# Unsplit buckets and the last normalisation step moved from VectorE to ScalarE in a four-layer graph network

**Profile.** One profiled execution on the slowest core, in us unless ns is written; L12 is line 12 of the kernel. 1 busy time (PEld: TensorE's weight loads), 2 busy tenths in 40 slices (PEclk: granted clock), 3 DMA queues, 4 the chain that ended last, 5 costly groups with the idle time before them and its releaser, 6 DMA issues. The chain is left out here.

```text
span 1829.9 us, 43572 instructions
## 1 busy us (share of the span) xinstructions
PE 1443.3 (79%) x12367; PEld 1312.5 (72%) x12367; DVE 1358.2 (74%) x2872; ACT 944.8 (52%) x1850; POOL 542.4 (30%) x576
## 2 busy tenths in 40 slices
PE   0079976999999983699999999869999799997000
PEld 0045556999999983698888888859999799996000
DVE  3199935999999978588888888846666577777165
ACT  0012245888888863477776777553444444444000
POOL 0300020000000011488788888740000000002384
PEclk9999998999999997799999999988999899999555
DMA  4100002333332200222222222100000000002222
GB/s 114 15 0 0 0 7 102 107 107 109 107 107 107 108 24 0 106 91 93 90 91 94 92 88 93 39 1 1 0 0 0 1 0 0 0 0 47 42 66 63
DMA packets 63472, 96.65 MB, mean 53 GB/s; under 512 B 25879, under 2 KB 37678, under 8 KB 63428
## 3 DMA queue, kind: packets, MB, share of 16 engines
q1 hardware_dynamic: 55028, 92.31, 14.7%
q0 software_dynamic: 4800, 3.59, 0.9%
q10 hardware_dynamic: 3600, 0.23, 0.1%
HBM read 89.25 MB, written 6.82 MB: 52 GB/s over the span
## 5 line engine op out<-in xcount | busy, mean ns | idle before, releaser
L1085 PE MATMUL sums<-hs,kept 125*125 125x260 f32 x2500 | 387.3, 296 | 0.8 <-ACT kept L1111 0.8
L1599 POOL TENSOR_TENSOR second<-message,first 128x520 fp32r<-128x520 f32 x250 | 343.2, 1388 | 130.0 <-ACT first L1762 128.5
L1085 PEld LDWEIGHTS sums<-hs,kept 125*125 125x125 f32 x2500 | 323.2, 189 | 1.1 <-issue 1.1
L1111 ACT CAST kept<-dense 125x500 fp32r<-125x500 f32 (+1 forms) x350 | 186.0, 532 | 233.1 <-PE dense L1074 233.1
L1034 DVE TENSOR_TENSOR arena<-ids,node_pairs 128x1000 bf16<-128x1000 bf16 (+1 forms) x300 | 215.4, 761 | 93.1 <-PE dense L1074 88.3
L1382 PE MATMUL edge_rows<-hs,from_target 125*128 125x256 f32 x1250 | 280.3, 307 | 0.0
L1336 ACT ACTIVATE first<-edge_rows,scale 128x256 fp32r<-128x256 f32 x525 | 237.2, 478 | 28.1 <-PE edge_rows L1382 25.5
L1668 DVE TENSOR_TENSOR message<-edge_rows,scale 128x520 f32<-128x520 f32 (+1 forms) x325 | 215.5, 672 | 44.6 <-PE edge_rows L1864 41.0
L1289 DVE SCALAR_TENSOR_TENSOR second<-edge_rows,scale,first 128x256 fp32r<-128x256 f32 x525 | 234.9, 477 | 16.7 <-ACT first L1336 14.0
L1864 PE MATMUL edge_rows<-hs,from_target 125*128 125x260 f32 x1250 | 229.5, 305 | 1.2
L1762 ACT CAST first<-message 128x520 fp32r<-128x520 f32 x250 | 156.4, 627 | 116.6 <-DVE message L1668 114.2
(11 more groups left out here) (188 smaller groups left out, 2573.2 us busy)
## 6 DMA issues: line engine op xcount, KB each, us to landing
arena<-rows_dram SPq DMA_DIRECT2D x100, 406.2 KB
arena<-rows_dram SPq DMA_DIRECT2D x100, 375.0 KB
targets_dram<-hx SPq DMA_DIRECT2D x25, 127.0 KB
x_sb<-in_x SPq DMA_DIRECT2D x1, 3125.0 KB
out_dram<-x_sb SPq DMA_DIRECT2D x5, 625.0 KB
w_sb<-in_w SPq DMA_DIRECT2D x4, 256.0 KB
dst_w<-in_dst ACTq DMA_DIRECT2D x25, 9.0 KB, 1.7
src_w<-in_src SPq DMA_DIRECT2D x25, 9.0 KB, 1.7
```

The costliest lines, as they stand in the source:

```text
L1085: last = pe.matmul(sums[slot][:, 0:FX], kept[(slot + g) % 2][:, b, :], m["hs"][:, part, i + b, :], start=i + b == 0 and part == 0, stop=i ...
L1111: act.copy(kept[(slot + g) % 2][:, 0:n, :], dense[(slot + g) % 2][:, 0:n * P].rearrange("p (b n) -> p b n", n=P)).then_inc(block_kept, 1)
L1599: pool.tensor_tensor(second[:, p, 0:wide], message[:, p, 0:wide], first[:, p, 0:wide].bitcast(F32), ALU.subtract).then_inc(seconds, 1)
```

**Old kernel.**

| | us |
|---|---|
| median of 3 runs | 1831.39 |
| lowest and highest | 1830.02, 1834.67 |
| the profiled execution: its time | 1831.61 |
| the profiled execution: its span | 1829.9 |
| TensorE busy | 1443.3 (79%) |
| VectorE busy | 1358.2 (74%) |
| ScalarE busy | 944.8 (52%) |
| GpSimd busy | 542.4 (30%) |

**Reference program.**

```python
def _layernorm(x, axis=-1, eps=1e-05):
    m = jnp.mean(x, axis=axis, keepdims=True)
    v = jnp.var(x, axis=axis, keepdims=True)
    return (x - m) / jnp.sqrt(v + eps)

# L0: weighted sum over edges
h = x @ kernel
msgs = edge_vals[:, None] * h[edge_col]
agg = jax.ops.segment_sum(msgs, edge_row, num_segments=N)
return jax.nn.relu(agg + bias)

# L1: attention with 4 heads of 64 over the edges
h = (x @ W).reshape(n, NHEAD, OUT_F)
e = jax.nn.leaky_relu(hl[row] + hr[col], negative_slope=ALPHA)
ee = jnp.exp(e - e_max[row])
att = ee / denom[row]
out_h = jax.ops.segment_sum(att[:, :, None] * h[col], row, num_segments=n)

x = _layernorm(x + _L0_gnn_ref(x, src, dst, edge_weight, ...))
x = _layernorm(x + _L1_gnn_ref(x, edge_index, ...))
```

**Modification.** In the first edge layer the four unsplit buckets become 4, 11, 17 and 23 (before: 6 and 18 on ScalarE, 12 and 23 on VectorE), and ScalarE scales all of them. In both edge layers the last step of the normalisation, (new - mean) * inv, becomes ScalarE's: it makes shift = -mean * inv and then new * inv + shift, at bucket 18 of the next tile in the first layer and unit 10 in the second. VectorE makes -mean.

```diff
+        self.less_mean, self.shift = sb("less_mean", [P, 1]), sb("shift", [P, 1])
+        self.shifted = ctx.enter_context(nc.semaphore(f"shifted_f{kind}"))
...
+    def scale(self, act, j):
+
+        act.wait_ge(self.rooted, j + 1)
+        act.activation(self.shift[:, :], self.less_mean[:, :], ACT.Copy, scale=self.inv[:, :]
+                       ).then_inc(self.shifted, 1)
+        act.wait_ge(self.shifted, j + 1)
+        act.activation(self.m["x"][:, at(j), :].rearrange("p o f -> p (o f)"), self.new, ACT.Identity,
+                       bias=self.shift[:, :], scale=self.inv[:, :]).then_inc(self.step, 1)
...
         if k == 2:
+            vec.tensor_scalar(self.less_mean[:, :], self.mean[:, 0:1], -1.0, None, ALU.mult)
             vec.tensor_scalar(self.mean[:, 1:2], self.mean[:, 1:2], EPS, None, ALU.add).then_inc(self.variance, 1)
...
-WHOLE0 = ((6, 18), (12, 23))
+WHOLE0 = ((4, 11, 17, 23), ())
...
-        fin_at = dict(zip([6, 8, 9, 11, 14], range(fin.parts - 1))) | {18: fin.parts - 1}
+        fin_at = dict(zip([6, 8, 9, 11, 14], range(fin.parts - 1)))
...
-                fin.tile(vec, TILES - 1, 0, F)
+                for k in range(fin.parts - 1):
+                    fin.part(vec, k, TILES - 1, 0, F)
...
+                    if last is not None and i == 18:
+                        fin.scale(act, last)
...
                 with_last(act, tile)
+                fin.scale(act, TILES - 1)
...
-        fin_at = {0: {4: (0,), 5: (1,), 8: (2, 3, 4), 11: (5,)},
-                  1: {4: (0, 1), 5: (2, 3), 8: (4, 5, 6), 11: (7,)}}[kind]
+        fin_at = {0: {4: (0,), 5: (1,), 8: (2, 3, 4)}, 1: {4: (0, 1), 5: (2, 3), 8: (4, 5, 6)}}[kind]
...
-                fin.tile(vec, TILES - 1, 0, wide)
+                for k in range(fin.parts - 1):
+                    fin.part(vec, k, TILES - 1, 0, wide)
...
+                    if last is not None and u == 10:
+                        fin.scale(act, last)
...
                 with_last(act, tile)
+                fin.scale(act, TILES - 1)
```

**Outcome.** New time over old: 1.0070, so slower.

The kernel became slower: 1845.63 us median of 4 runs (1841.60 to 1847.01) against 1831.87 us of before, a ratio of 1.0070 with a 95% interval of 1.0050 to 1.0091. The profiled execution took 1841.60 us, with a span of 1839.9 us. It was the fastest of the four, so its trace shows 10.0 us of the 13.8 by which the medians differ.

The account below looks back on a forecast made before the run. The prediction took TensorE to bound both edge layers, its idle time being all there is to win. It summed 1831.4 - 3 (first layer) - 6 (second) + 1 (last tiles) to about 1823 us, range 1806 to 1841 us.

Parts of the forecast that it names:

- the gain counted in the second layer: Second edge layer: VectorE's normalisation, 1.10 us a tile, goes to an engine with room; 6 of 14 us counted as won.
- the 3 us of the first layer: First edge layer: VectorE about 1.2 us per tile lighter, ScalarE about as loaded as TensorE; 3 of 7.5 us won.
- That TensorE bounds both layers, and that its waits for the one-hot rows are all there is to win: Both edge layers: TensorE busy 98.24 and 96.43 of 100 us; only its idle time, 7.5 and 14 us, can be won.
- That ScalarE would be some 97% used in the first layer: First edge layer: ScalarE gains about 1.6 us against some 2.1 us free of a tile of 14.7 us.
- The rival that rested on the full ScalarE: First edge layer: ScalarE limits, stretching each of 25 tiles by 0.6 us, about 1840 us; slower by over 0.3%: chance 0.19.
- That VectorE's 1.10 us for the normalisation step, moved to an engine with room, would win 6 of the second layer's 14 us of waiting: Second edge layer: transposes' waits for VectorE's one-hot rows, 14 us over 25 tiles, shrink by 6 us through VectorE's relief.
- That a longer last tile costs about 1 us: Last tile of each edge layer: one more hop between engines, together about 1 us lost.

**Why the prediction was wrong.**

The forecast was 1823 us, 3 us won in the first edge layer, 6 in the second and 1 lost; the kernel took 1845.63 us, 13.8 more than before. The step that failed is the gain counted in the second layer, which by the traces became 9.7 us longer; the 3 us of the first layer did not come either.

**The main cause of the loss.** In the second edge layer, VectorE's operation that builds the one-hot rows of the sources takes 0.61 us (0.65 in its larger size) when no subtraction of GpSimd's runs, but when GpSimd has just started one of its subtractions, which take 1.3 to 1.7 us, it finishes only some 1.7 us after that start or later. TensorE's transposes wait for these rows. Before the change they fell, in odd tiles, just ahead of a subtraction (0.64 us long). The change moved VectorE, ScalarE and with it GpSimd against each other, so that at both half-tile changes near the moved step the rows came just behind the start of one: in the even tile 0.98 us became 1.39, in the odd one 0.64 became 0.86, and the rows ended 1.8 us after a subtraction's start. The layer, from first to last gather, went from 436.6 to 446.3 us.

The runs show it from several sides. With only the place of ScalarE's step in its queue moved one unit later, and all work the same, the kernel took 1832.29 us, level with before. With ScalarE's step left out altogether, and VectorE not making it either, it took 1847.30 us, as slow as with it: the load of ScalarE is not the cause. With the exponential taken from behind the step it stayed at 1844.59 us; the 0.75 us that VectorE had waited for the exponential were gone, and the one-hot operation took 1.38 us instead of 0.86. With the subtractions cut to a quarter of their columns, in the kernel without the step, the operation of the larger size fell from 1387 to 659 ns on average and the kernel from 1847.30 to 1810.03 us; part of that gain can be GpSimd's own shorter work.

The average over the layer tells the same as the two tiles shown. The two operations of a tile took together 1.67 us before the change and 1.96 after it; 1.71 with the step one unit later in all tiles, 1.85 with it later in odd tiles alone, 2.22 with the step left out and 2.23 with the exponential first. The lengths of the layer go with them: 436.6 and 446.3 us; 436.0, 440.8, 448.6 and 448.3.

The Trainium skill, page "SBUF — State Buffer", section "Who interferes with whom", says that VectorE in its modes that use two ports and GpSimd share one pair of ports, that whichever issues first has it for the whole instruction, and that the other waits rather than runs slower. The traces agree that the operation waits: four that came 0.06, 0.34, 0.37 and 0.90 us behind the start of a subtraction of 1.31 us took 1.69, 1.39, 1.38 and 0.86 us, and all ended 1.73 to 1.76 us after that start. Less its own 0.61 or 0.65 us, each would have begun about 1.1 us after it (an estimate), whichever moment it came at; that is some 0.2 us before the end that the profile gives the subtraction, so the traces do not bear out the whole instruction to the last tenth.

**That TensorE bounds both layers, and that its waits for the one-hot rows are all there is to win**: TensorE stayed the busiest engine in both, but the gain did not follow. In the first layer the wait went from 6.6 us in 320 to zero and TensorE's busy share from 98.24 to 99.54%, as meant, but the layer went from 372.8 us to between 370.8 and 373.3 in the seven traces of kernels with the changed first layer. With the first layer's part alone the kernel took 1833.17 us, 1.0015 of before (1.0003 to 1.0027). Of the 3 us counted, nothing can be measured; why the shorter wait did not shorten the layer stays open.

**That ScalarE would be some 97% used in the first layer**: it reached 93%. The sum took 1.6 us a tile for the added work, as if activations ran one after the other; in 320 us after the change 454 first parts of 0.487 us, 221 us in all, kept ScalarE busy for only 192.7 us, so many of them began before the one ahead had ended. The rival that rested on the full ScalarE, the first layer's limiter with 1840 us in the end, came near the time by luck: that layer did not become longer.

**That VectorE's 1.10 us for the normalisation step, moved to an engine with room, would win 6 of the second layer's 14 us of waiting**: this is the step that failed. The wait of 10.1 us in 310 was put down to VectorE's load in sum. Some 0.7 of the 1.10 us was most likely a wait and no work, as the trace before could tell: the same operation takes 0.40 us in the first layer, where GpSimd runs no subtractions. (No run tests this for that operation itself.) With it taken away, VectorE waited for TensorE (0.42 and 0.39 us in the even tile, none of both before), and its next operation of that kind met the subtraction. Even in the best placement tried the second layer took 436.0 us against 436.6: VectorE's relief was worth nothing there. ScalarE's room, 29 of 100 us, was real; it said nothing of whom the step holds up in its queue, and through that of when GpSimd starts its subtractions.

**That a longer last tile costs about 1 us**: roughly right for the first layer as far as one trace of before can tell. The stretch from the last gather of the first layer to the first of the second took 80.5 us before, and 80.9 to 81.4 in the seven traces with that layer changed. Behind the second layer the term is not told apart: the stretch from its last gather to the first matmul of the next layer's sums took 58.9 us before, 59.7 to 61.0 in the six traces with that layer changed, and 62.0 with its part undone.

Open is how the loss divides between odd and even tiles. With the step moved later in odd tiles alone, the medians say that 10.4 us of it are theirs (1845.63 to 1835.27); by the traces the layer became 5.5 us shorter (446.3 to 440.8), out of the 10.3 that the move in all tiles brought (446.3 to 436.0). The traced execution after the change was 4 us faster than its median, which is a good part of the difference.

**What to carry to other kernels.**

If an operation takes much longer in one stage than in another (here 1.10 against 0.40 us), ask which neighbour it may be waiting for: in these profiles such a wait counted as busy time, and the line of the operation showed no idle time before it. Here moving it away handed the wait to the next operation of its kind rather than saving it. Before moving a step to an engine with idle time, look in the timeline at what stands behind it in that engine's queue, and at where the operations that wait for GpSimd will fall afterwards. Here cutting GpSimd's subtractions to a quarter of their columns took 37 us off, in a kernel that leaves out that work; relieving VectorE took off nothing in any place tried.

**What the hardware showed that was not expected.**

A kernel with more work on ScalarE was the faster one: with two more activations a tile in the second layer, at unit 11, it took 1832.29 us, and without them 1847.30 us. In the trace of the first, GpSimd waits 0.27 us for ScalarE at the end of an odd tile, and VectorE's one-hot operation begins in this gap and takes 0.65 us; in that of the second, four subtractions follow on each other and it takes 1.69 us. A dependent pair of activations on 125x1 and 125x256 in SBUF took 0.28 and 0.60 us with 0.40 us from start to start, against 0.478 us for one of 128x256 read from PSUM.
